# Moving the last rounding step of a feed-forward from VectorE to ScalarE, and reordering VectorE and TensorE around it

## The chip, the cores and the metric

One core of a Trainium2 chip (trn2). The metric is the device time of one execution, in microseconds (us). The profile is of one such execution, with every instruction of each engine.

## The reference

A cross-attention block followed by a ternary-weight feed-forward block, for 64 independent batches of 128 tokens of width 128, with a context of 77 keys of width 96:

```python
x = x + xattn(layernorm(x), ctx_768, Wq, Wk, Wv, Wo, bo)   # 16 heads of width 64, softmax over 77 keys
x = x + ffn(layernorm(x), w_gate, w_up, w_down)            # width 128 -> 512 -> 128

def bitlinear(x, w):
    scale = 127.0 / max(max(|x|, per token), 1e-5);  xq = clip(round(x * scale), -128, 127) / scale
    wq    = clip(round(w / mean|w|), -1, 1) * mean|w|
    return xq @ wq.T
ffn(x) = bitlinear(silu(bitlinear(x, w_gate)) * bitlinear(x, w_up), w_down)
```

## The kernel before

The work is software-pipelined over batches by hand. Every engine (SyncE for the transfers, GpSimd, ScalarE, VectorE, TensorE) runs its own instruction list; `steps` calls the engine's `step(i, ...)` for i = 0 to 67, and each step holds pieces of five batches. The order inside a step is the order in which the calls are written; between engines there are only semaphores. Nothing is scheduled by a compiler.

In step i the pieces are:

- Batch i: the scores (`make_scores`, L926: nine matmuls into the three banks of `score_ps`), their row maximum (`s_max`), the shift by it (`s_shift`), the exponential on ScalarE (`exp_scores`, two parts of 12 and 4 heads), the row sums and reciprocals (`s_sum`, `s_reciprocal`) and, on GpSimd, the multiplication by the reciprocal (`probabilities`).
- Batch i-1: the transposes of its probabilities (`transpose_p`, three fills), copies of them on ScalarE (`copy_pt`), the product with the projected values (`project`), and `add_y`.
- Batch i-2: second layer norm and quantization on VectorE (`x2_stats`, `x2_mean`, `x2_norm`, `x2_max`, `x2_step`, `x2_scale`, `x2_round`), with the reciprocal square root on GpSimd (`second_rstd`); the transpose (`transpose_x2`), its copy (`copy_x2t`), the gate and up products (`make_gate`, `make_up`) and the gate's tanh on ScalarE (`gate_tanh`).
- Batch i-3: the middle of the feed-forward on VectorE: `h_silu`, `h_times_up`, `h_max`, `h_step`, `h_scale`, `h_round` and `h_whole`. `h_round` multiplies by the scale and adds ROUND = 1.5 * 2^23, which rounds to a whole number; `h_whole` (L665) takes ROUND off again and writes bf16 into `hw`.
- Batch i-4: the transposes of `hw` (`transpose_h`), their copy (`copy_ht`), the down product (`make_down`) and `add_down`, which writes the output.
- Batch i+1: the transpose of its normalized x (`transpose_next_x`), split into a high part on ScalarE (`xt_lead`) and a low part on VectorE (`split_xt`), without which the next step's scores can't start.
- The next group of four batches: a quarter of its G matrices in four parts (`make_next_g(0)` to `(3)`: three matmuls each, two copies on ScalarE, a subtraction on GpSimd, `split_next_g`), and two or three fills of the projected values V (`make_v`, `copy_v`). `fills_at` gives three fills in odd steps and two in even ones.
- In steps with k = i % 4 equal to 1 or 2, a `stats_pair` on VectorE, for x of the group after the next.

The quantized h goes through one buffer: `h_round` writes `hr` (in `hbuf`), `h_whole` reads it. The banks `free_ps[0]` and `free_ps[1]` serve the transposes of the probabilities first and the gate and up products later in the same step; `free_ps[2]` serves the transposes of `hw` and then the down product. The calls of TensorE's step stood in this order: transpose_h, scores, G(0), V, transpose_p(0), G(1), transpose_p(1), down, transpose_p(2), project, G(2), next x, x2, V, gate, up, G(3), and a third V in odd steps.

## Time and profile before

| | |
|---|---|
| Time, median of 3 runs | 719.22 us (717.75 to 719.88) |
| The profiled execution | 714.63 us, span 712.6 us |
| Mean granted TensorE clock | 0.976 |
| TensorE matmul busy | 658.3 us (92%) |
| VectorE busy | 650.6 us (91%) |
| ScalarE busy | 522.4 us (73%) |
| GpSimd busy | 519.1 us (73%) |

The span runs from the first to the last instruction; the execution's own time lies 2.0 us above it. Busy times of TensorE hold modelled ends of pipelined matmuls, so its share is not that of its peak. A time in a timeline counts from the start of the span.

### The profile page before, as it was taken

To read this page: it belongs to the slowest core of one execution; us is meant where nothing else is said; L and a number is where in the kernel's file an instruction comes from. 1 tells how busy PE (TensorE), PEld (TensorE's weight loads), DVE (VectorE), ACT (ScalarE), POOL (GpSimd) and SP (SyncE) were. 2 spreads that over 40 slices of the span, in tenths; PEclk is the share of its full clock that TensorE was granted. 3 is DMA by queue.
4 is the path that set the end of the run, shared out by engine and by line. 5 is a ranking of instruction groups with operands and counts; after the bars stand their busy time and mean duration, and the time that the engine had idled before them with its cause. 6 is when DMAs were issued, how large, how long until landed. Compare 5 with 4: busy or idle time off the path is not lost.

```text
span 712.6 us, 14748 instructions
## 1 busy us (share of the span) xinstructions
PE 658.3 (92%) x4515; PEld 574.3 (81%) x4578; DVE 650.6 (91%) x1762; ACT 522.4 (73%) x1257; POOL 519.1 (73%) x794
## 2 busy tenths in 40 slices
PE   5789999999999999999999999999999999999873
PEld 5659888888888888888888888888888888887652
DVE  2666999999999999999999999999999999999984
ACT  2546778787887788777877787778777878787442
POOL 4045888788787977888788878888788878876340
PEclk9979999999999999999999999999999999999986
DMA  7156554656545464656545455655545465564310
GB/s 194 42 128 148 128 143 110 166 137 168 145 129 141 112 163 129 166 129 153 155 125 148 105 162 149 164 131 136 153 117 148 119 164 142 134 156 108 100 50 15
DMA packets 169453, 94.66 MB, mean 133 GB/s; under 512 B 5536, under 2 KB 164896, under 8 KB 169248
## 3 DMA queue, kind: packets, MB, share of 16 engines
q1 hardware_dynamic: 169376, 93.73, 51.5%
q8 instruction: 37, 0.61, 0.4%
q14 instruction: 40, 0.33, 0.1%
HBM read 49.14 MB, written 44.56 MB: 132 GB/s over the span
## 4 chain that ended last, share of the span: by engine, by line
PE 73%; DVE 14%; ACT 7%; issue 5%; DMA 1%; POOL 0%; another core or an unknown queue 0%; SPq 0%; DVEq 0%
PE score_ps L922 14%; PE free_ps L906 9%; PE score_ps L944 6%; PE score_ps L945 5%; PE score_ps L948 5%; PE g_ps L830 4%; PE g_ps L832 4%; PE g_ps L831 4%; PE v_ps L884 4%; PE v_ps L885 4%; PE v_ps L886 4%; PE free_ps L998 3%; ACT g_full L503 3%; PE free_ps L967 3%; DVE rowmax L714 2%
## 5 line engine op out<-in xcount | busy, mean ns | idle before, releaser
L395 POOL TENSOR_TENSOR g_lo<-g_full,g_hi 128x308 fp32r<-128x308 f32 x240 | 192.5, 802 | 55.2 <-ACT g_full L503 55.2
L479 ACT ACTIVATE g_hi<-g_ps 128x308 fp32r<-128x308 f32 x240 | 104.4, 435 | 98.7 <-PE g_ps L832 98.2
L402 POOL TENSOR_TENSOR prob<-prob,rowrcp 128x924 f32<-128x924 f32 (+1 forms) x128 | 167.3, 1308 | 7.9 <-DVE rowrcp L730 6.7
L922 PE MATMUL score_ps<-vp,prob_t 128*128 128x128 f32 (+1 forms) x1280 | 154.8, 276 | 0.5 <-DVE prob L721 0.4
L922 PEld LDWEIGHTS score_ps<-vp,prob_t 128*128 128x128 f32 (+1 forms) x1280 | 149.2, 193 | 1.3 <-DVE prob L721 1.3
L495 ACT ACTIVATE prob_t<-free_ps 128x512 f32<-128x512 f32 (+1 forms) x192 | 103.5, 542 | 35.7 <-PE free_ps L906 35.6
L714 DVE TENSOR_REDUCE rowmax<-score_ps 128x12 f32<-128x924 f32 (+1 forms) x128 | 101.4, 792 | 15.4 <-PE score_ps L948 14.8
L511 ACT ACTIVATE vst<-v_ps 122x512 f32<-122x512 f32 (+1 forms) x160 | 97.0, 606 | 13.1 <-PE v_ps L886 13.1
L721 DVE TENSOR_TENSOR prob<-score_ps,rowmax 128x924 f32<-128x924 f32 (+1 forms) x128 | 102.4, 800 | 4.4
L906 PE MATMUL free_ps<-ident,prob 128*128 128x128 f32 (+1 forms) x640 | 102.0, 276 | 2.1 <-POOL prob L402 1.9
L503 ACT ACTIVATE g_full<-g_ps 128x308 f32<-128x308 f32 x240 | 103.6, 432 | 0.0
L725 DVE TENSOR_REDUCE rowsum<-prob 128x12 f32<-128x924 f32 (+1 forms) x128 | 95.3, 786 | 4.0 <-ACT prob L523 4.0
L830 PE MATMUL g_ps<-ctx_hi,at_hi 96*128 96x308 f32 x240 | 94.4, 393 | 1.3 <-ACT g_full L503 1.2
L523 ACT ACTIVATE prob<-prob 128x924 f32<-128x924 f32 (+1 forms) x128 | 87.0, 754 | 0.0
L906 PEld LDWEIGHTS free_ps<-ident,prob 128*128 128x128 f32 (+1 forms) x640 | 75.9, 140 | 12.4 <-issue 2.9
L421 POOL TENSOR_TENSOR fdeq<-wdeq,xstep 128x2 f32<-128x2 f32 x64 | 12.5, 195 | 93.5 <-DVE xstep L688 93.5
L884 PE MATMUL v_ps<-wp_hi,ctx_hi 96*122 96x512 f32 (+1 forms) x160 | 71.2, 445 | 4.8 <-ACT vst L511 4.2
L944 PE MATMUL score_ps<-g_hi,xt_hi 128*128 128x462 f32 (+1 forms) x192 | 74.3, 387 | 0.1
L832 PE MATMUL g_ps<-ctx_hi,at_lo 96*128 96x308 f32 x240 | 73.2, 305 | 0.0
L831 PE MATMUL g_ps<-ctx_lo,at_hi 96*128 96x308 f32 x240 | 73.0, 304 | 0.0
L945 PE MATMUL score_ps<-g_hi,xt_lo 128*128 128x462 f32 (+1 forms) x192 | 68.5, 357 | 0.0
L948 PE MATMUL score_ps<-g_lo,xt_hi 128*128 128x462 f32 (+1 forms) x192 | 68.5, 357 | 0.0
(115 smaller groups left out, 1456.7 us busy)
## 6 DMA issues: line engine op xcount, KB each, us to landing
vp<-vp_dram SPq DMA_DIRECT2D x64, 576.0 KB, 5.1
vp_dram<-vst SPq DMA_DIRECT2D x64, 308.0 KB
vp_dram<-vst SPq DMA_DIRECT2D x32, 256.0 KB
vp_dram<-vst SPq DMA_DIRECT2D x32, 180.0 KB
x_in<-x_dram SPq DMA_DIRECT2D x16, 256.0 KB, 4.8
vp_dram<-vst SPq DMA_DIRECT2D x32, 128.0 KB
out_dram<-out_sb SPq DMA_DIRECT2D x16, 256.0 KB, 4.5
vp<-vp_dram SPq DMA_DIRECT2D x64, 40.0 KB, 5.1
```

The costliest lines, as they stand in the source:

```text
L395: pool.tensor_tensor(lo, g_full[:, n % 2, :].rearrange("p (b k) -> p b k", b=GROUP), hi.bitcast(F32), ALU.subtract).then_inc(g_split, 1)
L402: pool.tensor_tensor(part, part, rowrcp[:, j % 2, h0:h1].unsqueeze(2) .broadcast_to([128, h1 - h0, KEYS]), ALU.mult).then_inc(p_ready, 1)
L479: act.activation(g_hi[:, p, :, h * KEYS:(h + 1) * KEYS], bank_[:, 0:GCOLS] .rearrange("p (b k) -> p b k", b=GROUP), ACT.Copy).then_inc(g_h ...
L495: act.activation(prob_t[:, c0:c1, :], PT_BANK[n][:, 0:(c1 - c0) * TOKENS] .rearrange("p (c t) -> p c t", t=TOKENS), ACT.Copy).then_inc(pt_ ...
L503: act.activation(g_full[:, n % 2, :], g_ps[:, 0:GCOLS], ACT.Copy).then_inc(g_copied, 1)
L714: dve.tensor_reduce(out=mx, in_=ps, axis=AX.X, op=ALU.max).then_inc(max_done, 1)
L830: pe.matmul(out, at_hi[:, h, :], hi, start=True, stop=False)
L906: last = pe.transpose(PT_BANK[n][0:P_ROWS[c], (c - c0) * TOKENS:(c - c0 + 1) * TOKENS], prob[:, 1 - q, :, :].rearrange("p h k -> p (h k)") ...
L922: last = pe.matmul(y_ps, prob_t[0:P_ROWS[c], c, :], vp[0:P_ROWS[c], s, c, :], start=(c == 0), stop=(c == P_CHUNKS - 1))
L944: pe.matmul(out, xt_hi[:, q, :], hi, start=True, stop=False)
L945: pe.matmul(out, xt_lo[:, q, :], hi, start=False, stop=False)
L948: last = pe.matmul(out, xt_hi[:, q, :], lo, start=False, stop=True)
```

## The change

VectorE's `h_whole` is deleted. ScalarE does the same operation in a new `whole_h`: a Copy of `hr` with a bias of -ROUND, written as bf16 into `hw`, near the end of its step. VectorE's `h_round` therefore waits until ScalarE has read the `hr` of the batch before. The step orders of three engines change:

```diff
--- before.py
+++ after.py
@@ -538,6 +538,14 @@
                         act.activation(ht[:, :], ht_ps[:, :].bitcast(BF16)[:, 0:HIDDEN], ACT.Copy)\
                             .then_inc(ht_copied, 1)
 
+                def whole_h():
+                    b = i - 3
+                    if runs(b):
+                        act.wait_ge(h_rounded, b + 1)
+                        if runs(b - 1):
+                            act.wait_ge(ht_ready, b)
+                        act.activation(hw[:, :], hr, ACT.Copy, bias=-ROUND).then_inc(hw_done, 1)
+
                 def gate_tanh():
                     if runs(i - 2):
                         act.wait_ge(gate_ready, i - 1)
@@ -552,11 +560,11 @@
                 copy_ht()
                 copy_next_g(0)
                 copy_pt(0)
-                copy_v(*fills[0]) if fills else None
                 copy_pt(1)
                 copy_next_g(1)
                 copy_pt(2)
                 exp_scores(0, 0, 12)
+                copy_v(*fills[0]) if fills else None
                 exp_scores(1, 12, HEADS)
                 copy_next_g(2)
                 copy_x2t()
@@ -565,9 +573,10 @@
                 copy_v(*fills[1]) if fills else None
                 gate_tanh()
                 copy_next_g(3)
+                whole_h()
+                ctx_ahead()
                 for f, tv in fills[2:]:
                     copy_v(f, tv)
-                ctx_ahead()
 
             steps(step)
 
@@ -656,13 +665,9 @@
 
                 def h_round():
                     dve.wait_ge(hscale_done, i - 2)
+                    if runs(i - 4):
+                        dve.wait_ge(hw_done, i - 3)
                     dve.tensor_scalar(hr, hh, hscale[:, e:e + 1], ROUND, ALU.mult, ALU.add).then_inc(h_rounded, 1)
-
-                def h_whole():
-                    dve.wait_ge(h_rounded, i - 2)
-                    if runs(i - 4):
-                        dve.wait_ge(ht_ready, i - 3)
-                    dve.tensor_scalar(hw[:, :], hr, -ROUND, None, ALU.add).then_inc(hw_done, 1)
 
                 def x2_stats():
                     dve.wait_ge(y_added, i - 1)
@@ -760,53 +765,57 @@
                         split_wp(c)
                 if second:
                     x2_stats()
+                if i < 2:
+                    ternary_weights(i + 1)
                 if hidden:
                     h_silu()
                 if second:
                     x2_mean()
                 if hidden:
                     h_times_up()
-                if i < 2:
-                    ternary_weights(i + 1)
                 if scores:
                     s_max(0)
+                if scores:
+                    s_max(1)
+                if scores:
                     s_shift(0)
-                    s_max(1)
-                    s_shift(1)
                 if hidden:
                     h_max()
                 if second:
                     x2_norm()
-                add_down()
+                if scores:
+                    s_shift(1)
+                if hidden:
+                    h_step()
                 if second:
                     x2_max()
-                if hidden:
-                    h_step()
                 if second:
                     x2_step()
                 if hidden:
                     h_scale()
+                if k in (1, 2) and next_group(i) and next_group(i + GROUP):
+                    stats_pair(g + 2, p, turn + 2, 2 * k - 2)
                 if second:
                     x2_scale()
-                if hidden:
-                    h_round()
                 if second:
                     x2_round()
+                if scores:
+                    s_sum(0, 0, 12)
+                if scores:
+                    s_sum(1, 12, HEADS)
                 if i == 0:
                     stats_pair(1, 1, 1, 0)
                     stats_pair(1, 1, 1, 2)
                 if scores:
-                    s_sum(0, 0, 12)
-                    s_sum(1, 12, HEADS)
                     s_reciprocal(0, 0, 12)
-                    s_reciprocal(1, 12, HEADS)
                 if hidden:
-                    h_whole()
+                    h_round()
                 add_y()
                 if has_next(i):
                     split_xt(i + 1, xnt_ps, 1 - q)
-                if k in (1, 2) and next_group(i) and next_group(i + GROUP):
-                    stats_pair(g + 2, p, turn + 2, 2 * k - 2)
+                if scores:
+                    s_reciprocal(1, 12, HEADS)
+                add_down()
 
             steps(step)
 
@@ -993,6 +1002,9 @@
 
                 def make_up():
                     if runs(i - 2):
+                        if i < 3:
+                            pe.wait_ge(tern_ready, 1)
+                        pe.wait_ge(x2t_copied, i - 1)
                         if not runs(i - 1):
                             pe.wait_ge(up_used, i - 2)
                         pe.matmul(up_ps[:, :], x2t[:, :], tern[:, 1, :], start=True, stop=True).then_inc(up_ready, 1)
@@ -1005,23 +1017,23 @@
                     pe.wait_ge(wf_summed, 1)
                     pe.matmul(down_ps[:, 0:3], mean_ones[:, :], wsum[:, :], start=True, stop=True)\
                         .then_inc(wmean_ready, 1)
-                transpose_h()
                 make_scores()
                 make_next_g(0)
+                transpose_h()
                 make_v(*fills[0]) if fills else None
                 transpose_p(0)
+                transpose_p(1)
                 make_next_g(1)
-                transpose_p(1)
-                make_down()
                 transpose_p(2)
                 project()
                 make_next_g(2)
+                transpose_x2()
                 transpose_next_x()
-                transpose_x2()
                 make_v(*fills[1]) if fills else None
+                make_down()
                 make_gate()
+                make_next_g(3)
                 make_up()
-                make_next_g(3)
                 for f, tv in fills[2:]:
                     make_v(f, tv)
 
```

The two waits added to `make_up` are those of `make_gate`, which stands ahead of it.

What stands in the program of each engine, at three places. Line numbers of the kernel after are 9 higher in TensorE's part and in VectorE's up to `h_scale`, and 5 higher from VectorE's `x2_stats` to `add_down`; `h_round` (L659) becomes L670. The names are those of the tiles written and read.

VectorE before, from the first row maximum of a step on:

```order
L714 TENSOR_REDUCE rowmax<-score_ps 128x12
L721 TENSOR_TENSOR prob<-score_ps,rowmax 128x924
L714 TENSOR_REDUCE rowmax<-score_ps 128x4
L721 TENSOR_TENSOR prob<-score_ps,rowmax 128x308
L645 TENSOR_REDUCE hmax<-hbuf 128x1
L678 TENSOR_SCALAR x2n<-x,mv,rstd 128x128
L754 SCALAR_TENSOR_TENSOR out_sb<-free_ps,ddeq,x 128x128
L683 TENSOR_REDUCE xmax<-x2n 128x1
```

and after:

```order
L719 TENSOR_REDUCE rowmax<-score_ps 128x12
L719 TENSOR_REDUCE rowmax<-score_ps 128x4
L726 TENSOR_TENSOR prob<-score_ps,rowmax 128x924
L654 TENSOR_REDUCE hmax<-hbuf 128x1
L683 TENSOR_SCALAR x2n<-x,mv,rstd 128x128
L726 TENSOR_TENSOR prob<-score_ps,rowmax 128x308
L659 TENSOR_SCALAR hstep<-hmax 128x1
L688 TENSOR_REDUCE xmax<-x2n 128x1
```

The second maximum now stands ahead of the first shift, hmax and x2n stand between the two shifts, and the output's operation (`add_down`, L754 and L759) is gone from here to the step's end.

VectorE before, from `x2_step` to `split_xt`, in a step with k = 1 (its stats pair follows behind the last row):

```order
L688 TENSOR_SCALAR xstep<-xmax 128x1
L655 RECIPROCAL hscale<-hstep 128x1
L693 RECIPROCAL xscale<-xstep 128x1
L659 TENSOR_SCALAR hbuf<-hbuf,hscale 128x512
L697 TENSOR_SCALAR x2r<-x2n,xscale 128x128
L725 TENSOR_REDUCE rowsum<-prob 128x12
L725 TENSOR_REDUCE rowsum<-prob 128x4
L730 RECIPROCAL rowrcp<-rowsum 128x12
L730 RECIPROCAL rowrcp<-rowsum 128x4
L665 TENSOR_SCALAR hw<-hbuf 128x512
L743 TENSOR_TENSOR x<-score_ps,xb 128x128
L587 TENSOR_TENSOR xt_lo<-score_ps,xt_hi 128x128
```

and after, also k = 1:

```order
L693 TENSOR_SCALAR xstep<-xmax 128x1
L664 RECIPROCAL hscale<-hstep 128x1
L588 BN_STATS bst<-x_in 128x6 x2
L592 BN_AGGR mv<-bst 128x2 x2
L698 RECIPROCAL xscale<-xstep 128x1
L702 TENSOR_SCALAR x2r<-x2n,xscale 128x128
L730 TENSOR_REDUCE rowsum<-prob 128x12
L730 TENSOR_REDUCE rowsum<-prob 128x4
L735 RECIPROCAL rowrcp<-rowsum 128x12
L670 TENSOR_SCALAR hbuf<-hbuf,hscale 128x512
L748 TENSOR_TENSOR x<-score_ps,xb 128x128
```

The `stats_pair` (L588, L592) stands between `x2_step` and `x2_round`; the multiplication and rounding of h (L670) has moved from ahead of the row sums to behind the reciprocal of the first 12 heads; the `hw` operation (L665) is gone; `split_xt` is the next row, and the second reciprocal and `add_down` follow it.

TensorE before, from the transposes of the next x to the next step's scores, in a step with two fills:

```order
L825 MATMUL score_ps<-ident,xn 128x128
L958 MATMUL score_ps<-ident,x2r 128x128
L884 MATMUL v_ps<-wp_hi,ctx_hi 128x512
L885 MATMUL v_ps<-wp_lo,ctx_hi 128x512
L886 MATMUL v_ps<-wp_hi,ctx_lo 128x512
L992 MATMUL free_ps<-tern,x2t 128x512
L998 MATMUL free_ps<-tern,x2t 128x512
L830 MATMUL g_ps<-ctx_hi,at_hi 128x308
L831 MATMUL g_ps<-ctx_lo,at_hi 128x308
L832 MATMUL g_ps<-ctx_hi,at_lo 128x308
L967 MATMUL free_ps<-ident_bf,hw 128x128 x4
L944 MATMUL score_ps<-g_hi,xt_hi 128x462
```

and after:

```order
L967 MATMUL score_ps<-ident,x2r 128x128
L834 MATMUL score_ps<-ident,xn 128x128
L893 MATMUL v_ps<-wp_hi,ctx_hi 128x512
L894 MATMUL v_ps<-wp_lo,ctx_hi 128x512
L895 MATMUL v_ps<-wp_hi,ctx_lo 128x512
L984 MATMUL free_ps<-tern,ht 128x128 x4
L1001 MATMUL free_ps<-tern,x2t 128x512
L839 MATMUL g_ps<-ctx_hi,at_hi 128x308
L840 MATMUL g_ps<-ctx_lo,at_hi 128x308
L841 MATMUL g_ps<-ctx_hi,at_lo 128x308
L1010 MATMUL free_ps<-tern,x2t 128x512
L953 MATMUL score_ps<-g_hi,xt_hi 128x462
```

The transposes of `hw` (L967) have left this place, for one behind the next step's scores and G(0); the down product (L984) has come in ahead of gate (L1001), and up (L1010) stands behind G(3).

## Rows read from the trace of the kernel before

**Rows 1.** The page, part 1: busy us (share of the span), number of instructions.

```profile
PE 658.3 (92%) x4515; PEld 574.3 (81%) x4578; DVE 650.6 (91%) x1762; ACT 522.4 (73%) x1257; POOL 519.1 (73%) x794
```

**Rows 2.** Four steps (k = 3, 0, 1, 2): window, us, busy us (number), granted clock, DMA.

```profile
396.41:406.91 10.50, 10.23 (x72) 8.86 (x73) 10.29 (x31) 8.46 (x22) 9.21 (x14) 1.00 0.31 78
406.91:416.79 9.88, 9.56 (x73) 8.45 (x71) 9.31 (x25) 7.89 (x20) 7.72 (x13) 1.00 0.67 181
416.79:427.05 10.26, 9.94 (x72) 8.90 (x73) 10.09 (x27) 8.12 (x22) 8.54 (x14) 1.00 0.46 116
427.05:436.90 9.85, 9.53 (x73) 8.38 (x71) 9.71 (x28) 7.86 (x20) 7.55 (x13) 1.00 0.74 195
```

**Rows 3.** TensorE timeline, k = 3, then k = 2: start, duration, line, operation.

```profile
403.72 0.27 PE L825 MATMUL score_ps<-ident,xn 128*128 128x128 f32 x1
404.19 0.30 PE L958 MATMUL score_ps<-ident,x2r 128*128 128x128 f32 x1 [0.20 <-DVE x2r L697]
404.80 0.40 PE L886 MATMUL v_ps<-wp_hi,ctx_lo 96*122 96x512 f32 x1
405.30 0.49 PE L830 MATMUL g_ps<-ctx_hi,at_hi 96*128 96x308 f32 x1
405.90 0.48 PE L884 MATMUL v_ps<-wp_hi,ctx_hi 96*122 96x512 f32 x1
406.70 0.40 PE L967 MATMUL free_ps<-ident_bf,hw 128*128 128x128 bf16 x4
...
434.36 0.27 PE L825 MATMUL score_ps<-ident,xn 128*128 128x128 f32 x1
434.47 0.27 PE L958 MATMUL score_ps<-ident,x2r 128*128 128x128 f32 x1
435.04 0.40 PE L886 MATMUL v_ps<-wp_hi,ctx_lo 96*122 96x512 f32 x1
435.78 0.49 PE L830 MATMUL g_ps<-ctx_hi,at_hi 96*128 96x308 f32 x1
```

**Rows 4.** VectorE timeline, steps k = 0 and 1, same columns.

```profile
413.04 0.15 DVE L655 RECIPROCAL hscale<-hstep 128x1 f32<-128x1 f32 x1
...
415.47 0.87 DVE L665 TENSOR_SCALAR hw<-hbuf 128x512 bf16<-128x512 f32 x1
...
418.34 1.12 DVE L714 TENSOR_REDUCE rowmax<-score_ps 128x12 f32<-128x924 f32 x1
419.49 1.12 DVE L721 TENSOR_TENSOR prob<-score_ps,rowmax 128x924 f32<-128x924 f32 x1
...
421.03 0.48 DVE L721 TENSOR_TENSOR prob<-score_ps,rowmax 128x308 f32<-128x308 f32 x1
421.43 0.68 DVE L645 TENSOR_REDUCE hmax<-hbuf 128x1 f32<-128x512 f32 x1
...
426.51 0.47 DVE L579 BATCH_NORM_STATS2 bst<-x_in 128x6 f32<-128x128 f32 x2
...
427.29 0.26 DVE L669 BATCH_NORM_STATS2 bst<-x 128x6 f32<-128x128 f32 x1
```

**Rows 5.** GpSimd timeline, same columns.

```profile
415.27 0.78 POOL L395 TENSOR_TENSOR g_lo<-g_full,g_hi 128x308 fp32r<-128x308 f32 x1 [0.56 <-ACT g_full L503]
416.02 1.91 POOL L402 TENSOR_TENSOR prob<-prob,rowrcp 128x924 f32<-128x924 f32 x1
...
420.83 0.55 POOL L412 TENSOR_TENSOR rstd<-rstd,minus_half 128x1 f32<-128x1 f32 x1
```

**Rows 6.** Groups of instructions by line: busy us, mean ns, idle before.

```profile
L665 DVE TENSOR_SCALAR hw<-hbuf 128x512 bf16<-128x512 f32 x64 | 42.5, 664 | 0.0
L538 ACT ACTIVATE ht<-free_ps 128x512 bf16<-128x512 bf16 x64 | 38.6, 603 | 5.6 <-PE free_ps L967 5.6
L659 DVE TENSOR_SCALAR hbuf<-hbuf,hscale 128x512 f32<-128x512 f32 x64 | 30.6, 478 | 0.0
L754 DVE SCALAR_TENSOR_TENSOR out_sb<-free_ps,ddeq,x 128x128 f32<-128x128 f32 x64 | 22.1, 346 | 3.4 <-PE free_ps L975 3.4
```

## The prediction

> **What bounds the kernel now.** I read the page's busy line first, then one period of four steps, then the handovers inside it. The busy line has TensorE at 92% and VectorE at 91% of the span, ScalarE and GpSimd at 73% [rows 1]; matmul ends are modelled, so the two high numbers don't say which of them sets the pace. The work repeats every four batches: four steps in a row take 10.50, 9.88, 10.26 and 9.85 us from score matmul to score matmul, 40.49 together [rows 2]. By k = i % 4 they are k = 3, 0, 1, 2. Odd k has three V fills on TensorE, even k two; k = 1 and 2 have the statistics pair on VectorE.
>
> TensorE's own waits in that period show when a step in which it arrives late is set against one in which it doesn't [rows 3]. At k = 3 the transpose of x2 starts 0.47 behind that of the next x (403.72 to 404.19), at k = 2 0.11 behind (434.36 to 434.47): 0.36 is a wait for x2r, once in four steps. From the last fill matmul to G's first it is 0.50 at k = 3 (404.80 to 405.30) and 0.74 at k = 2 (435.04 to 435.78): the gate product waits 0.24 for ScalarE's copy of x2t, in three steps of four. From G's first matmul to the scores it is 1.12 at k = 2 (435.78 to 436.90), where the parts take 0.60 (405.30 to 405.90) and 0.21 (406.70 to 406.91): 0.31 is a wait for hw and for xt_lo, in the two steps with two fills. Together 0.36 + 3 x 0.24 + 2 x 0.31 = 1.70, so TensorE's floor is 40.49 - 1.70 = 38.8 per period.
>
> VectorE's busy times in the four windows add up to 39.40 of 40.49 [rows 2], and from rowmax to hmax its instructions stand without a gap over 0.03 [rows 4]. VectorE sets the pace and TensorE is 4% behind it: relief of VectorE can bring at most those 4%.
>
> **The change part by part.**
>
> *hw leaves VectorE.* It took 0.87 at 415.47 [rows 4] and 0.664 in the mean [rows 6]; as the next instruction may start some 0.08 before such an end, about 0.58 of VectorE per step goes away.
>
> *hw on ScalarE.* Its lower bound is the copy of ht, 0.60, as wide and as narrow in its output [rows 6]; the upper is hw's longest on VectorE, 0.87 [rows 4]. I take 0.65, nearer to the row of its own engine. It stands behind the last G copy, over 1 us after h_round, and ScalarE rises from 73% to some 79%. Next on ScalarE is the copy of ht, which now waits for a transpose behind scores and G(0). So hw costs nothing on the path; without that cover it would be 0.65 per step.
>
> *Interleaving on VectorE.* Two maxima and two shifts take 3.09 (418.34 to 421.43). A dependent one starts 0.03 after its predecessor ends (418.34 + 1.12 to 419.49), an independent one 0.08 before (421.03 + 0.48 to 421.43) [rows 4]. Two dependent joints go: 0.22. With the 0.58 the VectorE step is 0.8 lighter.
>
> *TensorE's moves.* They remove no instruction. The transposes of h behind G(0) no longer hold the scores for hw, so the 0.31 in two steps should go. The down product ahead of gate, about as long as the four h transposes (0.21), gives the x2t copy that much time: of the 0.24 only 0.05 is left. A fill matmul behind a bf16 block starts slower; I put 0.09 on it, four times. New floor: 38.8 + 0.36 = 39.15. A step with two fills is then 9.88 - 0.24 - 0.31 + 0.09 + 0.05 = 9.47, one with three 10.26 - 0.24 + 0.09 + 0.05 = 10.16. The later add_down matters only for the output store, whose buffer is not needed soon, and at the very end.
>
> *The v copy behind exp(0).* It moves exp(1) by a copy; exp(0) itself stays where it is, as ht's copy comes in ahead and the v copy leaves. VectorE reaches the first rowsum earlier and waits a few tenths there in steps without statistics: that part of its gain isn't usable.
>
> *What comes back.* GpSimd and VectorE get in each other's way. GpSimd's split of G ran 415.27 to 416.05 [rows 5]; hw, issued at 415.47 in the middle of it, ended at 416.34, 0.29 behind it, and so took 0.87, where h_round, as wide, takes 0.478 [rows 4, 6]. h_round and x2_round are the same kind of instruction and now come at other moments.
> (a) x2_round against the G(1) split, which follows xstep through two tiny GpSimd operations; I put it 0.7 to 1.5 behind xstep. The statistics pair (0.78, 426.51 to 427.29) now stands between xstep and x2_round, so x2_round is issued at about 1.15, inside the split, and ends at 1.65. xstep stands 6.13 behind the scores (413.04 - 406.91); without add_down (0.346 less 0.08) [rows 6] and the 0.22 it is 5.65, and x2_round ends at 7.3. TensorE arrives at about 7.3 too (434.47 - 427.05 = 7.42, h in, down out, x2 now ahead of x): nothing at k = 2. At k = 1 two delays add up. VectorE comes 0.2 late out of the shorter k = 0 step. And rstd2, ready at 4.59 behind the scores now (420.83 + 0.55 - 416.79) [rows 5], is ready at about 5.1, because GpSimd's chain hangs on the G(2) copy while the step before has shrunk by 0.4, and x2_norm wants it 0.4 earlier than before. x2_round then ends near 7.85: TensorE waits **0.5**.
> (b) h_round against the G(2) split (8.36 to 9.14 behind the scores: 415.27 - 406.91). At k = 2, with statistics, h_round is issued at 8.7 and held until 9.4; add_y and split_xt follow, split_xt ends at 9.75, and the scores, due at 9.47, wait **0.3**.
> (c) Leftovers at k = 0 and 3: **0.15** together.
> The period becomes 39.15 + 0.5 + 0.3 + 0.15 = 40.1 against 40.49: 0.39 saved. It holds for 57 steps, 14.25 periods: 5.5 us. In the last full steps, with neither G nor fills, VectorE alone sets the pace and could gain 0.8; three of them at 0.5 give 1.5. In the drain hw crosses to another engine, +0.2. Sum: -6.8 us. The profiled execution took 714.63, the runs shown have a median of 719.22, 4.6 above it; I take the difference over: 719.22 - 6.8 = 712.4.
>
> **The rivals.**
> *The floor is reached.* Collisions (a) and (b) are cleared by a shift of 0.2 in either engine. Then 40.49 - 39.3 = 1.19 per period, 14.25 times, and 1.3 at the end: -18, 701. Against it stands that the G(1) split follows xstep at a fixed distance.
> *No gain.* TensorE is held by the ring tanh, silu, times_up, rowmax, shift, project. With gate behind down, I lay tanh's end at 9.8, silu to rowmax at 1.5, the end of shift(0) 2.6 later, 13.9; the next project would start at 14.1. Only 0.2 is spare, and 0.1 more per step than laid out on two handovers eats the 0.39. Or (a) costs 0.9 instead of 0.5. Time 719.
> *Slower.* h_round loses a race. It stands directly behind the reciprocal that releases GpSimd's 12-head multiply (1.91, at 416.02) [rows 5]. If GpSimd's operation comes first, h_round waits 1.9, and add_y, split_xt and the scores with it; a step then grows by some 1.2. It decides from 0.39 / 1.2, one step in twelve; if every second step loses, it is 2 x 1.2 - 0.39 = +2.0 per period, +29, with the tail's 1.3 off about 747. Against it: hw stood in the same race, behind the other reciprocal, and where it was queued behind the split it still ran ahead of the multiply that came next (it ended at 416.34, the multiply had been begun at 416.02).
> The Trainium skill has a rule for this place (SBUF — State Buffer, "Who interferes with whom"): a Vector tensor_scalar in a two-port mode and a GpSimd operation exclude each other for a whole instruction, and whichever starts first has the ports. By that rule, the trace agrees as far as hw's 0.87 goes; it bears out (a), (b) and this rival alike, and leaves open who is first.
>
> **How the numbers follow.** About 0.3%, 2.2 us, is what a measurement of this kernel can tell from no change. Forecast (706 to 716.5): 0.62. Floor (699 to 706): 0.15. No gain: 0.12. Slower: 0.11. Faster is the first two, 0.77. The range goes down to 702, which takes in about half of the floor's case, and up to 719.5, which takes in most of no gain; 0.2 stays outside.
>
> **What would show it.** Right: VectorE's busy time down by some 42 us and ScalarE's up by as much; no wait of the h transposes for hw; a period near 40.1; TensorE waiting for x2r mainly at k = 1; h_round longer than 0.48 in some steps; a new wait of rowsum for exp. Wrong: an h_round of 2 us; TensorE waiting for GpSimd's probabilities or for shift(0) in each step; hw above 0.87 on ScalarE.

## The result and the profile after

The changed kernel takes 716.17 us (median of 20 runs, 711.73 to 717.39), the kernel before 718.77 us (20 runs, 715.15 to 721.04). The ratio is 0.9972, with a 95% interval of 0.996 to 0.9985: 0.28% faster, 2.0 us (the two medians lie 2.6 us apart), where 0.95% was forecast. The profiled execution took 714.72 us.

Part 1 of the page after, to be set beside [rows 1]:

```profile
PE 666.2 (93%) x4578; PEld 575.2 (81%) x4578; DVE 638.3 (90%) x1698; ACT 554.9 (78%) x1321; POOL 509.1 (71%) x794
```

VectorE gave up 42.5 us of hw, but its busy time fell by 12.3 only (a fall of some 42 was to be the sign of a right prediction), and ScalarE's rose by 32.5. The groups of instructions say where VectorE's relief went; they answer to [rows 6], which has hw and h_round of before:

```profile
L547 ACT ACTIVATE hw<-hbuf 128x512 bf16<-128x512 f32 x64 | 42.7, 668 | 1.4 <-DVE hbuf L670 1.4
L683 DVE TENSOR_SCALAR x2n<-x,mv,rstd 128x128 f32<-128x128 f32 x64 | 39.2, 612 | 7.3 <-POOL rstd L412 7.3
L670 DVE TENSOR_SCALAR hbuf<-hbuf,hscale 128x512 f32<-128x512 f32 x64 | 37.8, 591 | 0.0
L702 DVE TENSOR_SCALAR x2r<-x2n,xscale 128x128 f32<-128x128 f32 x64 | 22.2, 347 | 2.4 <-DVE xscale L698 0.2
```

The same two of before, which no group above has:

```profile
L678 DVE TENSOR_SCALAR x2n<-x,mv,rstd 128x128 f32<-128x128 f32 x64 | 22.0, 344 | 0.4 <-POOL rstd L412 0.4
L697 DVE TENSOR_SCALAR x2r<-x2n,xscale 128x128 f32<-128x128 f32 x64 | 18.0, 281 | 0.0
```

x2n (written by `x2_norm`) costs 17.2 us more than before and waits 6.9 more, h_round (L670) 7.2 more, x2r (written by `x2_round`) 4.2 more: 28.6 us longer in all, and 6.9 of waiting, in instructions that compute what they computed before.

The windows of one period, k = 0, 1, 2, 3 (columns as in [rows 2]):

```profile
371.78:381.19 9.41, 9.41 (x71) 8.27 (x69) 8.98 (x24) 7.73 (x20) 7.12 (x12) 1.00 0.74 201
381.19:392.32 11.13, 10.48 (x75) 9.02 (x75) 10.53 (x31) 9.37 (x23) 9.14 (x15) 1.00 0.43 105
392.32:402.19 9.87, 9.53 (x71) 8.30 (x69) 9.44 (x27) 8.42 (x22) 7.23 (x13) 1.00 0.65 150
402.19:412.47 10.28, 10.28 (x72) 9.04 (x73) 9.91 (x27) 8.80 (x23) 8.95 (x14) 1.00 0.47 118
sum 40.69, PE 39.71 PEld 34.63 DVE 38.87 ACT 34.33 POOL 32.44; mean PE 9.93 PEld 8.66 DVE 9.72 ACT 8.58 POOL 8.11
```

The period has become longer, 40.69 against 40.49. In two steps TensorE is busy all the time by the profile (9.41 and 10.28); k = 1, at 11.13, is the long one. Its VectorE timeline (start, duration, line, operation):

```profile
386.41 0.80 DVE L683 TENSOR_SCALAR x2n<-x,mv,rstd 128x128 f32<-128x128 f32 x1 [0.19 <-POOL rstd L412]
...
387.88 0.15 DVE L693 TENSOR_SCALAR xstep<-xmax 128x1 f32<-128x1 f32 x1
...
388.96 0.43 DVE L702 TENSOR_SCALAR x2r<-x2n,xscale 128x128 f32<-128x128 f32 x1
```

GpSimd's, of the same stretch:

```profile
385.82 0.55 POOL L412 TENSOR_TENSOR rstd<-rstd,minus_half 128x1 f32<-128x1 f32 x1
386.34 0.79 POOL L395 TENSOR_TENSOR g_lo<-g_full,g_hi 128x308 fp32r<-128x308 f32 x1
...
388.53 0.78 POOL L395 TENSOR_TENSOR g_lo<-g_full,g_hi 128x308 fp32r<-128x308 f32 x1
```

and TensorE's:

```profile
388.60 0.30 PE L841 MATMUL g_ps<-ctx_hi,at_lo 96*128 96x308 f32 x1
389.54 0.30 PE L967 MATMUL score_ps<-ident,x2r 128*128 128x128 f32 x1 [0.65 <-DVE x2r L702]
```

x2_norm waits for rstd2 (the 128x1 rstd of L412). GpSimd goes on from rstd2 to its split of G(0) at once (386.34), x2_norm is issued 0.07 behind it and ends at 387.21, 0.08 behind the split's end at 387.13: 0.80 for an instruction of 0.34 (the mean of before). x2_round is issued inside the split of G(1) (388.53 to 389.31) and ends 0.08 behind that. TensorE, ready at 388.74 (0.14 behind the start of its last G matmul), starts the transpose at 389.54: 0.80 of waiting, of which the modelled end of that matmul (388.90) hides all but the 0.65 in the row.

At k = 2 it is h_round, on VectorE:

```profile
400.80 0.93 DVE L670 TENSOR_SCALAR hbuf<-hbuf,hscale 128x512 f32<-128x512 f32 x1
401.65 0.28 DVE L748 TENSOR_TENSOR x<-score_ps,xb 128x128 f32<-128x128 f32 x1
401.86 0.27 DVE L596 TENSOR_TENSOR xt_lo<-score_ps,xt_hi 128x128 fp32r<-128x128 f32 x1
```

with GpSimd's split of G(2) and TensorE's first score matmul, which waits for xt_lo:

```profile
400.66 0.79 POOL L395 TENSOR_TENSOR g_lo<-g_full,g_hi 128x308 fp32r<-128x308 f32 x1 [1.26 <-ACT g_full L503]
```
```profile
402.19 0.47 PE L953 MATMUL score_ps<-g_hi,xt_hi 128*128 128x462 f32 x1 [0.34 <-DVE xt_lo L596]
```

Where the time is between the ends of the run is told by x2_stats, one in each step; here those of batches 4, 52 and 63 before, then after:

```profile
103.72 0.26 DVE L669 BATCH_NORM_STATS2 bst<-x 128x6 f32<-128x128 f32 x1
...
589.15 0.26 DVE L669 BATCH_NORM_STATS2 bst<-x 128x6 f32<-128x128 f32 x1
...
696.70 0.29 DVE L669 BATCH_NORM_STATS2 bst<-x 128x6 f32<-128x128 f32 x1
```
```profile
107.57 0.28 DVE L674 BATCH_NORM_STATS2 bst<-x 128x6 f32<-128x128 f32 x1
...
595.04 0.28 DVE L674 BATCH_NORM_STATS2 bst<-x 128x6 f32<-128x128 f32 x1
...
697.67 0.28 DVE L674 BATCH_NORM_STATS2 bst<-x 128x6 f32<-128x128 f32 x1
```

The twelve periods take 485.43 before and 487.47 after (40.45 and 40.62 each), the last eleven steps 107.55 and 102.63. The start was 3.85 later. Windows of 30 to 72 us, before and then after, show the granted clock of that stretch:

```profile
30.00:72.00 42.00, 36.36 (x171) 28.39 (x171) 24.34 (x54) 22.66 (x53) 17.34 (x22) 0.84 0.53 129
```
```profile
30.00:72.00 42.00, 35.49 (x150) 26.96 (x149) 21.49 (x47) 19.65 (x44) 15.05 (x17) 0.76 0.44 107
```

Before, TensorE had 0.84 of its clock there in the profiled execution, after 0.76; the two levels are 2.4 and 1.2 GHz. At the lower level all that waits for TensorE starts later. This differs from run to run of the same kernel (a mean clock of 0.968 to 0.980 over the 20 runs after, 717 to 712 us) and says nothing on the change: the kernel with the statistics pair at the end of the step (below), whose start is that of the change, had 0.84 in this stretch, and its x2_stats of batch 4 stood at 104.31, 0.6 behind that of before.

The last eleven steps hold such a stretch too, in the kernel before. Two of its steps, one behind the other:

```profile
658.73:668.13 9.40, 7.33 (x52) 5.76 (x51) 9.31 (x27) 4.51 (x10) 3.96 (x8) 0.99 0.62 159
668.13:678.69 10.56, 8.55 (x54) 7.02 (x52) 9.30 (x26) 4.41 (x9) 3.95 (x8) 0.85 0.20 59
```

The second, at 0.85 of the clock, is 1.2 us longer than its neighbour, and VectorE stands idle 1.20 in it until the scores are there. The kernel after has 1.00 in its steps of that place. So 1.2 of the 4.9 us that the last steps gained come from this one execution and not from the change.

### The profile page after: what moved, and what is told of

It is laid out like the page before. It is cut to its first block, busy times and chain, and to the rows that moved or that the text cites. A ratio compares the mean times of both kernels' runs of the same rounds, so it can differ in the third digit from the quotient of the medians.

```text
span 712.9 us, 14876 instructions
## 1 busy us (share of the span) xinstructions
PE 666.2 (93%) x4578; PEld 575.2 (81%) x4578; DVE 638.3 (90%) x1698; ACT 554.9 (78%) x1321; POOL 509.1 (71%) x794
## 4 chain that ended last, share of the span: by engine, by line
PE 55%; DVE 21%; POOL 12%; issue 7%; ACT 3%; DMA 1%; SPq 0%; DVEq 0%; POOLq 0%; ACTq 0%
PE score_ps L931 11%; PE free_ps L915 6%; POOL prob L402 5%; PE score_ps L953 4%; PE score_ps L957 4%; PE v_ps L893 4%; DVE prob L726 4%; PE score_ps L954 3%; POOL g_lo L395 3%; PE v_ps L895 3%; PE v_ps L894 3%; PE g_ps L839 3%; PE g_ps L840 3%; PE g_ps L841 3%; DVE rowsum L730 2%
## 5 line engine op out<-in xcount | busy, mean ns | idle before, releaser
L402 POOL TENSOR_TENSOR prob<-prob,rowrcp 128x924 f32<-128x924 f32 (+1 forms) x128 | 163.0, 1274 | 12.8 <-DVE rowrcp L735 12.8
L511 ACT ACTIVATE vst<-v_ps 122x512 f32<-122x512 f32 (+1 forms) x160 | 99.4, 621 | 17.0 <-PE v_ps L895 15.1
L503 ACT ACTIVATE g_full<-g_ps 128x308 f32<-128x308 f32 x240 | 105.9, 441 | 0.0
L719 DVE TENSOR_REDUCE rowmax<-score_ps 128x12 f32<-128x924 f32 (+1 forms) x128 | 96.0, 792 | 10.5 <-PE score_ps L957 10.5
L538 ACT ACTIVATE ht<-free_ps 128x512 bf16<-128x512 bf16 x64 | 38.2, 597 | 83.1 <-PE free_ps L976 83.1
L495 ACT ACTIVATE prob_t<-free_ps 128x512 f32<-128x512 f32 (+1 forms) x192 | 96.1, 535 | 3.8 <-PE free_ps L915 3.6
L915 PE MATMUL free_ps<-ident,prob 128*128 128x128 f32 (+1 forms) x640 | 94.9, 279 | 2.4 <-POOL prob L402 1.3
L523 ACT ACTIVATE prob<-prob 128x924 f32<-128x924 f32 (+1 forms) x128 | 96.1, 751 | 1.4 <-DVE prob L726 1.2
L915 PEld LDWEIGHTS free_ps<-ident,prob 128*128 128x128 f32 (+1 forms) x640 | 70.4, 139 | 18.9 <-issue 5.8
L893 PE MATMUL v_ps<-wp_hi,ctx_hi 96*122 96x512 f32 (+1 forms) x160 | 80.3, 502 | 5.5 <-ACT vst L511 5.5
```

The lines of the kernel that those rows point to most:

```text
L402: pool.tensor_tensor(part, part, rowrcp[:, j % 2, h0:h1].unsqueeze(2) .broadcast_to([128, h1 - h0, KEYS]), ALU.mult).then_inc(p_ready, 1)
L503: act.activation(g_full[:, n % 2, :], g_ps[:, 0:GCOLS], ACT.Copy).then_inc(g_copied, 1)
L511: act.activation(vst[0:rows, n // 2, n % 2 * 512:(n % 2 + 1) * 512], v_ps[0:rows, :], ACT.Copy)\
L893: pe.matmul(out, hi, whi, start=True, stop=False)
L915: last = pe.transpose(PT_BANK[n][0:P_ROWS[c], (c - c0) * TOKENS:(c - c0 + 1) * TOKENS], prob[:, 1 - q, :, :].rearrange("p h k -> p (h k)") ...
```

## The experiments

Each was timed against the kernel before on the same chip. Periods are four steps from score matmul to score matmul near 400 us, out of one profiled execution each; the kernel before has 40.49. "Held" is said of a VectorE instruction that takes longer than it does alone and ends right behind a GpSimd operation.

| kernel | period, us | ratio to before (95%) |
|---|---|---|
| the change | 40.69 | 0.9972 (0.996 to 0.9985) |
| split of G(0) waits for x2n | 40.20 | 0.9922 (0.9899 to 0.9945) |
| rstd2 first | 39.88 | 0.9875 (0.9849 to 0.9902) |
| statistics pair at the end | 39.83 | 0.9830 (0.9793 to 0.9867) |
| h_round early | 40.79 | 1.0056 (1.0037 to 1.0076) |
| before, hw on ScalarE alone | 44.3 | 1.0841 (1.0810 to 1.0872) |
| before, hw on ScalarE, TensorE's order, add_down last | 39.48 | 0.9768 (0.9745 to 0.9792) |
| rstd2 first, pair at the end | 39.5 or 40.2 | 0.9854 (0.9828 to 0.9881) |
| the same and h_round early | 39.14 | 0.9725 (0.9681 to 0.9769) |
| pair at the end, h_round early | 39.89 | 0.9848 (0.9821 to 0.9875) |
| all three, no interleaving | 39.64 | 0.9846 (0.9820 to 0.9872) |
| all three, pairs at k = 1 and 3 | 39.50 | 0.9761 (0.9736 to 0.9787) |
| all three, split of G(0) waits for x2n | 40.53 | 0.9971 (0.9952 to 0.9990) |

Theory 1 was: the lost gain lies in VectorE's tensor_scalar operations on SBUF being held by GpSimd, above all x2n at k = 1. The rival: TensorE's or ScalarE's new order, or VectorE's load, holds the step.

**The split of G(0) waits for x2n**

```diff
                 second_rstd()
+                if runs(i - 2):
+                    pool.wait_ge(x2n_done, i - 1)
                 split_next_g(0)
```

> The changed kernel, with one wait more: GpSimd's split of G(0) begins only when x2_norm is done. Theory 1 (collisions): in the k = 1 step x2n took 0.80 us instead of 0.34, because the split that follows rstd2 was ahead of it; TensorE then waited 0.8 us for x2r. With the wait x2n takes 0.34 in every step and the k = 1 step falls from 11.13 to about 10.7 us, the period of four steps from 40.69 to about 40.2; GpSimd's split comes later but has 1 us of slack. Rival (the new order of TensorE and ScalarE holds the step, x2n only fills a gap): x2n shortens, the k = 1 step stays above 11.0 and the period within 0.1 of 40.69.

x2n: 0.341 in the mean, where the change has 0.612. The k = 1 step fell to 10.70, the period to 40.20, and the time by 0.5% of that before. A wait added to GpSimd made the kernel faster: the collision at x2n is shown, and its price in the k = 1 step, 0.43.

**rstd2 first**

```diff
                 second_rstd()
                 split_next_g(0)
+                group_part(i - 1, (i - 1) % TURN, (i - 1) // GROUP)
                 second_scales()
...
-                if next_group(i):
-                    if k == 0:
-                        norm_rstd(g + 1, 1 - p)
...
```

> The changed kernel, with GpSimd's per-group operation (reciprocal root, centring, scaling or bias) moved from the end of its step to behind the next step's split of G(0), so that rstd2 comes first. Theory 1: x2_norm at k = 1 neither waits 0.19 for rstd2 nor collides; x2r is then held only by the statistics pair and the G(1) split, TensorE's wait for x2r falls from 0.8 to about 0.2, the k = 1 step to about 10.5, the period to about 40.0. The step with k = 3 loses its x2n wait as well, without gain. Rival: x2r isn't what holds the step; period within 0.1 of 40.69.

k = 1 took 10.39, the period 39.88. But x2n took 0.528 in the mean (1.02 in one step of four): the group's operation now stands where x2_norm comes in another step. The step that TensorE waited in is cured; the collision has moved to k = 3, where it costs nothing that shows: that step takes 10.15, as with the added wait.

**The statistics pair at the end of VectorE's step**

```diff
-                if k in (1, 2) and next_group(i) and next_group(i + GROUP):
-                    stats_pair(g + 2, p, turn + 2, 2 * k - 2)
...
                 add_down()
+                if k in (1, 2) and next_group(i) and next_group(i + GROUP):
+                    stats_pair(g + 2, p, turn + 2, 2 * k - 2)
```

> The changed kernel, with the statistics pair of the k = 1 and k = 2 steps back at the end of VectorE's step, as in the kernel before. Theory 1: x2_round comes 0.78 earlier and ahead of GpSimd's G(1) split; TensorE's wait for x2r goes at k = 1 in spite of the late x2n; h_round at k = 2 comes before the G(2) split and is not held, so the scores there lose their wait of 0.5. k = 1 about 10.3, k = 2 about 9.5, period about 39.6 to 39.9. Rival (order of TensorE and ScalarE holds it, or VectorE's load does, which is unchanged by the move): period above 40.4.

Period 39.83: k = 1 10.36 and k = 2 9.44, as laid out. k = 3 became the long one (10.84). VectorE enters it late out of the short k = 2, and x2n is held in it, 0.80; where rstd2 comes first too, x2n takes 0.34 to 0.49 there and k = 3 10.5 to 10.6.

**h_round ahead of x2_round**

```diff
                 if second:
                     x2_scale()
+                if hidden:
+                    h_round()
                 if second:
                     x2_round()
...
-                if hidden:
-                    h_round()
```

> The changed kernel, with h_round back ahead of x2_round, as in the kernel before. Theory 1: two opposite effects. h_round no longer meets the G(2) split at k = 2 (0.93 us there becomes 0.48) and the scores' wait of 0.5 for xt_lo goes; but behind the statistics pair it meets the G(1) split and x2_round stands behind it, so x2r comes 0.5 later at k = 1 and about 0.5 too late at k = 2. Period about 41.2, slower than 40.69. Rival (VectorE's load alone counts): no change, 40.6 to 40.8.

0.56% slower than the kernel before and 0.8% slower than the change, as theory 1 says; but the period, 40.79, is not its 41.2 and lies in the rival's 40.6 to 40.8. The rival's "no change" doesn't hold step by step: k = 0 and k = 2 gained (9.18, 9.43), k = 1 and k = 3 lost (11.42, 10.76). The twelve periods of the run have a mean of 40.9, as one h_round in step 47 was held for 1.09 and made its step 0.9 longer. Four of the kernels below have the same single hold in step 47; why in that step stays open.

**The kernel before, with hw on ScalarE alone**

```diff
                 copy_next_g(3)
+                whole_h()
...
-                if hidden:
-                    h_whole()
```

> The kernel before, with one part of the change alone: the subtraction of the rounding constant goes from VectorE to ScalarE (behind the last G copy). All orders stay as before, so the transposes of h still stand first in TensorE's step. Theory 1: VectorE loses 0.6 a step, the collisions of the new order are absent; but the transposes of h now wait for ScalarE, whose hw ends about 1 us after the scores would start (0.95 + 0.69 in the changed kernel), so TensorE waits 0.5 to 1.2 in every step and the time rises by 20 to 60 us. Rival (VectorE's relief is what counts): period 39.6 to 40.2 and faster by 4 to 12 us.

8.4% slower, 60 us, at the upper end of what theory 1 said. The waits of this kernel (engine, line, what for: us in total, times, longest):

```profile
PEld free_ps L970 <- ACT hw L547: 88.9, 64, 2.2
...
PE free_ps L970 <- ACT hw L547: 65.7, 64, 1.9
```

The transposes of h, first in TensorE's step, wait for hw in all 64 steps. Without TensorE's new order the move costs 60 us.

**The kernel before, with hw on ScalarE, TensorE's order, and add_down last**

The edit above, TensorE's calls as in the change, and `add_down` at VectorE's end:

```diff
-                add_down()
                 if second:
                     x2_max()
...
                     stats_pair(g + 2, p, turn + 2, 2 * k - 2)
+                add_down()
```

> The kernel before, with hw on ScalarE and TensorE's new order, and add_down at the end of VectorE's step (the new order of TensorE needs it); VectorE otherwise in its order of before: maxima and shifts in sequence, h_round ahead of x2_round, both reciprocals together, statistics pair near the end. Theory 1 (the new places of the statistics pair and h_round cost what the move gains): x2r is early, no collisions, period 39.6 to 39.9, last steps as short as in the changed kernel; 1.5 to 2.2% faster than before. Rival (TensorE's order or ScalarE's load costs it): period 40.5 or more, no faster than the changed kernel.

2.3% faster than before, a little beyond theory 1's line, period 39.48; x2n takes 0.346, h_round 0.496, x2r 0.281: no collisions, but for one h_round of 1.10 in step 47. So hw on ScalarE, TensorE's order and add_down at the end are worth 2.3%, and what else the change does gives 2.0 of them back: VectorE's other moves, and the order of ScalarE's copies, which this kernel has as before. TensorE's order is excluded as the cause by this run, ScalarE's by the kernel with three edits below, which has it and takes 0.9725.

**rstd2 first and the pair at the end**

Both edits above together.

> The changed kernel with two of the edits: GpSimd's group operation behind the split of G(0), statistics pair at the end of VectorE's step. Theory 1: both causes of a late x2r are gone, only TensorE's own floor (39.2 to 39.4) and leftovers stay: period 39.3 to 39.7. Rival: within 0.1 of the kernel with the statistics pair alone moved, whichever that is, since the late rstd2 is covered there.

The period is 39.49 or 40.17, 39.92 in the mean, and the kernel is no faster than with the pair alone (0.9854 against 0.9830): the rival's line; theory 1's 39.3 to 39.7 missed. x2n is held in this kernel too, 0.525 in the mean, and the periods say what it costs: in those of 40.1 to 40.2 x2n takes 1.2 at k = 2 and h_round behind it 0.86 to 0.88, in those of 39.5 they take 0.34 and 0.42.

**The same and h_round early**

> As the kernel with two edits, and h_round back ahead of x2_round. Theory 1: h_round then meets neither split; x2_round stands at the edge of the G(1) split (about 0.66 behind xstep, the split at 0.69). Period 39.3 to 39.6, the best of all, 2 to 3% faster than the kernel before. Rival: x2_round falls behind the start of the split and waits 0.8 for it; period above 40.

0.9725, the best kernel of all; 698.6 us, 2.7% faster where theory 1 said 2 to 3; its period, 39.14, lies under the 39.3 to 39.6. Its period in windows (k = 3, 0, 1, 2):

```profile
390.75:401.19 10.44, 10.44 (x74) 9.04 (x75) 10.15 (x31) 9.42 (x24) 9.54 (x14) 1.00 0.53 132
401.19:410.48 9.29, 9.29 (x70) 8.26 (x69) 8.38 (x24) 7.76 (x20) 7.14 (x13) 1.00 0.71 190
410.48:420.71 10.23, 10.23 (x73) 9.07 (x74) 9.57 (x30) 9.05 (x23) 8.92 (x14) 1.00 0.48 126
420.71:429.89 9.18, 9.18 (x70) 8.23 (x69) 8.76 (x25) 7.79 (x20) 7.03 (x13) 1.00 0.58 152
sum 39.14, PE 39.14 PEld 34.61 DVE 36.86 ACT 34.01 POOL 32.63; mean PE 9.79 PEld 8.65 DVE 9.21 ACT 8.50 POOL 8.16
```

TensorE is busy in all of 39.14 us by the profile, and 39.15 was laid out as its floor; but that they agree is chance. k = 3 takes 10.44 where k = 1, with as many matmuls, takes 10.23, and k = 0 9.29 where k = 2 takes 9.18: at 2 x (10.23 + 9.18) = 38.82 TensorE would still keep up. At k = 3 x2n is held for 0.55.

**The pair at the end and h_round early, GpSimd as it was**

> The changed kernel with VectorE's two edits (statistics pair at the end of the step, h_round ahead of x2_round) and GpSimd's order left as it is. x2n still collides at k = 1 (0.8 instead of 0.34), but with neither the statistics pair nor a held x2_round behind it x2r should end about 7.6 behind the scores, where TensorE arrives at 7.5. Theory 1 (only what arrives behind TensorE costs): period 39.2 to 39.4, within 0.3% of the kernel with all three edits. Rival (each collision costs its own length): 0.65 more than with all three, 39.8.

39.89: near the rival's number; theory 1's 39.2 to 39.4 missed. x2n is held at 0.80 in two steps of four, but not at one price: k = 1 takes 10.46 for the 10.23 of all three edits, k = 3 11.0 for 10.44. rstd2 first is worth 1.2% here, 1.0% in the change itself, and nothing where the pair alone had been moved: the edits don't add up.

**All three, without interleaving**

```diff
                 if scores:
                     s_max(0)
-                if scores:
-                    s_max(1)
-                if scores:
                     s_shift(0)
+                    s_max(1)
+                    s_shift(1)
...
-                if scores:
-                    s_shift(1)
```

> The kernel with all three edits, and VectorE's maxima and shifts back in sequence (max, shift, max, shift). If the interleaving saves 0.22 a step as the joints of the kernel before say, VectorE needs 0.22 more; it has room in the three-fill steps and little in the two-fill ones, so the period rises from 39.15 by 0 to 0.3, and the last steps, where VectorE alone counts, take 0.2 each more. If the time between two dependent operations is spent anyway, nothing changes at all.

The period rose by 0.50, more than both expected. x2n came 0.6 later in VectorE's step and is held again (0.587 in the mean, 0.407 with interleaving). In the last steps, where x2n is free in both kernels, each step took 0.3 to 0.4 more; that much is the joints on VectorE. How much of the 0.50 they make up in the periods stays open.

**All three, pairs at k = 1 and 3**

```diff
-                if k in (1, 2) and next_group(i) and next_group(i + GROUP):
-                    stats_pair(g + 2, p, turn + 2, 2 * k - 2)
+                if k in (1, 3) and next_group(i) and next_group(i + GROUP):
+                    stats_pair(g + 2, p, turn + 2, k - 1)
```

> The kernel with all three edits, and the statistics pairs in the steps with k = 1 and 3 (three fills each) instead of 1 and 2. In the kernel with all three edits k = 3 takes 10.45 and k = 1 10.23, since VectorE enters k = 3 late out of the two-fill step with a pair. Theory 1: k = 3 falls to about 10.2, the period from 39.15 to 38.9, 3.5 us. Rival (TensorE's floor is reached): within 0.1.

Both expectations missed: 39.50 in most periods (39.1 in a few), longer; k = 3 stays at 10.46, and k = 0 takes 9.6 where it took 9.29. x2n takes 0.661 in the mean. In the instance at 398.11 it was issued while GpSimd's scaling of x ran (397.94 to 398.98) and ended at 399.07: where x2_norm came late enough to pass before, it now meets the group's operation.

**All three, and the split of G(0) waits for x2n**

> The kernel with all three edits, and GpSimd's split of G(0) waiting until x2_norm is done. With all three edits x2n still took 0.55 us in some k = 3 steps, and that step 10.45 instead of 10.23. Theory 1: x2n takes 0.34 in every step, k = 3 falls to 10.25 to 10.35, the period from 39.2 to about 39.0, the time by 2 us at most. Rival (the k = 3 step is long because VectorE comes late from the two-fill step with a statistics pair): period stays at 39.1 to 39.2.

A miss, and the plainest lesson. The edit that gained 0.5% above costs 2.5% here: 0.9971, period 40.53, of which k = 3 takes 11.6 for 10.44. x2n takes 0.339 everywhere, as meant, but the split and the group's operation behind it, held back, now lie over h_round and x2_round. VectorE at k = 3:

```profile
408.76 1.20 DVE L676 TENSOR_SCALAR hbuf<-hbuf,hscale 128x512 f32<-128x512 f32 x1
409.88 0.85 DVE L708 TENSOR_SCALAR x2r<-x2n,xscale 128x128 f32<-128x128 f32 x1
```

and GpSimd:

```profile
407.89 0.78 POOL L395 TENSOR_TENSOR g_lo<-g_full,g_hi 128x308 fp32r<-128x308 f32 x1 [2.09 <-DVE x2n L689]
408.63 1.04 POOL L364 TENSOR_TENSOR xn<-xn,rstd 128x512 f32<-128x512 f32 x1
409.63 1.01 POOL L376 TENSOR_TENSOR ctx_lo<-ctx_in,ctx_hi 96x308 fp32r<-96x308 f32 x1
```

h_round ends at 409.96, 0.29 behind the scaling (409.67); x2r at 410.73, 0.09 behind ctx_lo (410.64).

## Why the prediction missed

The sign was right, and the range holds the median; the size was wrong, -0.28% for -0.95%. Part of that nearness is luck: the periods were to save 5.5 us and cost 2.0, the end of the run was to save 1.3 and saved 5.5, 1.2 of it by the clock. Without the lower clock in the one step of before, the profiled executions give 2.0 - 3.7 - 0.6 = -2.3 us behind the start, which agrees with the measured 2.0 to 2.6.

- *VectorE sets the pace, TensorE 4% behind, with a floor of 39.15 in the new order.* Right in kind: with VectorE relieved and its holds mostly gone, 39.14 was reached. The floor was put 0.33 too high: the steps that nothing holds add up to 38.82, so no run shows the 0.36 for fill matmuls behind bf16 blocks in the sum. (The prediction's own steps, 9.47 and 10.16, add up to 39.26 and not to 39.15.)
- *hw on ScalarE costs 0.65 and nothing on the path; behind TensorE's new order.* Right: 0.668. The cover was named, and without it the kernel is 8.4% slower.
- *Interleaving, 0.22.* Right: in the last steps, where nothing is held, maxima, shifts, hmax and x2n take 3.67 (665.24 to 668.91) for 3.94 before (680.38 to 684.32): 0.27.
- *Collision (b), h_round against the G(2) split at k = 2, a wait of 0.3.* Right in mechanism: h_round ended at 401.73 (laid out: 9.4 behind the scores; measured 9.41), the step took 9.87 for 9.77. The price is larger than 0.3, as the scores could have come at 9.18 and not at 9.47.
- *Collision (a): "x2_round then ends near 7.85: TensorE waits" 0.5.* **This step failed.** The delays of rstd2 and of VectorE were right (x2_norm waited for rstd2, ready at 5.18 behind the scores where 5.1 was laid out), but x2_norm was taken to run freely as soon as rstd2 was there. It is the same kind of instruction as h_round, and what GpSimd does next after rstd2 is a split of G: x2n was held too, 0.80 for 0.34, and again 0.80 at k = 3. x2r ended 8.20 behind the scores (389.39 - 381.19), TensorE waited 0.8. (The row at 413.04 that was read as xstep is hscale's, 0.07 behind xstep; little hangs on it.) The step took 11.13 where 10.16 + 0.5 was laid out: 0.47 more, and the kernel with the added wait gives 0.43 of it back (10.70). Against the 10.23 of a free step (a) costs 0.90, which is what the rival "no gain" had put on it.
- *Leftovers of 0.15 at k = 0 and 3.* Near by the steps laid out: 9.41 + 10.28 is 0.06 above 9.47 + 10.16. Counted from the free steps the whole is 38.82 + 0.90 (k = 1) + 0.74 (k = 2 and 3) + 0.23 (k = 0) = 40.69, where 39.15 + 0.5 + 0.3 + 0.15 = 40.1 was laid out: the holds cost twice what was put on them, and the floor that was too high hid a part.
- *Last steps: -1.5, drain +0.2.* Wrong to the other side: the last eleven steps gained 4.9, of which 1.2 is the stretch of lower clock in the kernel before, and the drain 0.6 (15.9 to 15.3 us behind the last x2_stats). The steps without G have no splits to collide with; they became shorter by 0.3 to 0.9 each. The whole gain of the change lies in the end of the run; the periods lost 2.0 us.
- *The rival "slower": h_round behind the 12-head multiply.* Did not happen: no h_round of the change lasts more than 0.93, and at 400.80 it was once more ahead of the multiply that began at 401.41.

The Trainium skill's rule (SBUF — State Buffer, "Who interferes with whom") names tensor_scalar for this mutual exclusion, and x2_norm is one. The trace agrees. The prediction had laid two of VectorE's three wide tensor_scalars of the step against GpSimd's splits, and not the third. All three were held, and every held one of the change ends 0.08 to 0.09 (128 columns) or 0.28 to 0.29 us (512 columns) behind a GpSimd operation: 44 x2n, 26 x2r and 27 h_round.

## What to carry to other kernels

When VectorE and GpSimd both work on SBUF, list every VectorE instruction of the kind that GpSimd can hold, and lay each against GpSimd's timeline in the new order; an instruction that waits for GpSimd's result is easily held, as GpSimd's next operation starts at once. The sign in a trace is not idle time but a longer duration of the same instruction. Relief of the engine that sets the pace is worth only what is left after the new order's collisions: here 2.3% with VectorE's old order, 0.3% with the new. Such edits don't add up, since each shifts the meeting points of the others (the same wait: +0.5% in one kernel, -2.5% in another).

## What the runs showed of the hardware

- VectorE's tensor_scalar on SBUF, issued while a GpSimd tensor_tensor runs, ends at a fixed time behind that one's end (0.08 or 0.28 us), whenever it was issued: 0.34 becomes 0.80, 0.48 becomes 0.93, or 1.20 where the GpSimd operation was the longer scaling (1.04). GpSimd's reciprocal root for a group, on 4 columns, holds nothing though it takes 1.0: without interleaving, the x2n issued 0.5 into it takes 0.34. VectorE's reductions kept their mean durations within 0.01 us from the kernel before to the change.
- A kernel became faster by a wait: 0.5% from one semaphore wait on GpSimd.
- The granted TensorE clock between 30 and 72 us differs from execution to execution (0.84 and 0.76, with x2_stats of batch 4 3.85 us apart), and a single step at 0.85 was 1.2 us longer: each is of the size of this change. The periods of one profile mostly repeat within 0.15 us (40.56 to 40.69 in the change) and separate kernels that the total doesn't, but not all do: one kernel alternates between 39.5 and 40.2, and five have a single step that is 0.9 to 1.0 us longer.
